# Order of issue in an attention network on one core: norms, weight loads, tail borders, and dense work against maxima within a unit

**Trace summary.** One profiled execution on the slowest core, in us unless ns is written; L12 is line 12 of the kernel. 1 busy time (PEld: TensorE's weight loads), 2 busy tenths in 40 slices (PEclk: granted clock), 3 DMA queues, 4 the chain that ended last, 5 costly groups with the idle time before them and its releaser, 6 DMA issues. The chain is left out here.

```text
span 5620.4 us, 72744 instructions
## 1 busy us (share of the span) xinstructions
PE 4657.5 (83%) x28170; PEld 1973.8 (35%) x28170; DVE 3006.0 (53%) x7312; ACT 2369.7 (42%) x3133; POOL 450.9 (8%) x1236
## 2 busy tenths in 40 slices
PE   1488889888888889898888888988888789895785
PEld 1123233232333335454333323323233254442453
DVE  3356565565565655453755656556565564552122
ACT  0265555555555422213555555655555512121110
POOL 3000000010000000010100000000000000001211
PEclk9699999999999878869999999989999888697898
DMA  4520211202102031302121120220211211312342
GB/s 151 224 70 1 64 44 40 64 15 70 47 24 78 5 73 38 73 18 64 43 55 51 28 70 9 56 82 2 64 45 44 43 49 31 75 33 92 92 100 77
DMA packets 241373, 324.43 MB, mean 58 GB/s; under 512 B 66263, under 2 KB 220995, under 8 KB 237712
## 3 DMA queue, kind: packets, MB, share of 16 engines
q1 hardware_dynamic: 220736, 257.36, 17.0%
q10 hardware_dynamic: 14160, 53.55, 2.7%
q0 software_dynamic: 6144, 9.02, 0.8%
HBM read 187.38 MB, written 136.84 MB: 58 GB/s over the span
## 5 line engine op out<-in xcount | busy, mean ns | idle before, releaser
L1085 ACT ACTIVATE E<-PS 128x768 f32<-128x768 f32 x2592 | 2027.6, 810 | 2099.4 <-PE PS L883 1590.7
L1250 DVE TENSOR_REDUCE MX<-PS 128x1 f32<-128x384 f32 x2304 | 1198.1, 550 | 665.7 <-PE PS L914 657.9
L897 PE MATMUL PS<-E,VV 128*32 128x384 f32 x10368 | 1183.6, 528 | 1.5 <-ACT E L1085 0.9
L914 PE MATMUL PS<-AK,AQ 64*128 64x384 f16 x2880 | 793.6, 354 | 324.6 <-DVE MX L1250 178.7
L883 PE MATMUL PS<-AQ,AK 64*128 64x384 f16 x2880 | 504.2, 349 | 78.2 <-ACT E L1085 29.5
L883 PE MATMUL PS<-CLR 64*128 64x384 f16 x2304 | 391.7, 339 | 42.4 <-DMA CLR<-scratch_PDI 29.9
L914 PEld LDWEIGHTS PS<-AK,AQ 64*128 64x128 f16 x2880 | 228.1, 97 | 551.0 <-DVE MX L1250 266.4
L1247 DVE TENSOR_REDUCE MX<-PS 128x3 f32<-128x384 f32 x576 | 301.6, 552 | 204.2 <-PE PS L921 140.4
L883 PEld LDWEIGHTS PS<-AQ,AK 64*128 64x128 f16 x2880 | 137.8, 94 | 756.7 <-ACT E L1085 350.0
L1271 DVE COPY OS<-PS 128x384 f32<-128x384 f32 x216 | 119.9, 555 | 503.3 <-PE PS L897 503.3
L897 PEld LDWEIGHTS PS<-E,VV 128*32 128x32 f32 x10368 | 215.2, 111 | 397.2 <-issue 387.4
(11 more groups left out here) (202 smaller groups left out, 4697.8 us busy)
## 6 DMA issues: line engine op xcount, KB each, us to landing
scratch_PDI<-PARTS SPq DMA_DIRECT2D x220, 288.0 KB, 3.4
CLR<-scratch_PDI SPq DMA_DIRECT2D x136, 192.0 KB, 3.7
scratch_XD<-DW ACTq DMA_DIRECT2D x12, 1914.0 KB, 27.9
DW<-scratch_XD SPq DMA_DIRECT2D x32, 576.0 KB, 6.6
AK<-scratch_PDI SPq DMA_DIRECT2D x80, 192.0 KB, 3.4
AQ<-scratch_PDI SPq DMA_DIRECT2D x80, 192.0 KB, 3.8
CLR<-scratch_PDI SPq DMA_DIRECT2D x136, 96.0 KB, 2.5
w<-in_W SPq DMA_DIRECT2D x16, 768.0 KB, 5.8
```

The costliest lines, as they stand in the source:

```text
L897: last = v.eng.matmul(PS[32 * j:32 * j + 32, AVB, 0:HALF], VV[:, v.attn, kt, (g * G + j) * (DH + 1):(g * G + j) * (DH + 1) + 32], half_of( ...
L914: last = v.eng.matmul(out, AQ[rows(par), pair, qt * P:(qt + 1) * P], AK[rows(par), pair, half * HALF:(half + 1) * HALF], start=True, stop= ...
L1085: v.inc(v.eng.activation(halves(exp_tile(u)), src, ACT.Exp, bias=bias, scale=scale), "e_act")
L1250: v.inc(dve.tensor_reduce(MX[:, half, h * NT + qt:h * NT + qt + 1], src, AX.X, ALU.max), "max_dve")
```

**Starting point.**

| what | value |
|---|---|
| time, median of 3 (range) | 5593.07 us (5585.86 to 5598.97) |
| the profiled execution | 5622.24 us, span 5620.4 us |
| granted TensorE clock, mean | 0.89 |
| TensorE matmuls (PE) busy | 4657.5 us, 83% |
| VectorE (DVE) busy | 3006.0 us, 53% |
| ScalarE (ACT) busy | 2369.7 us, 42% |
| GpSimd (POOL) busy | 450.9 us, 8% |

**Task.**

```python
for i in range(4):                      # 12 heads of 16 features
    q, k, v, c = (heads(x @ W[i] + b[i]) for W, b in ...)
    p1 = softmax(1 - cosine(c, c) + eye)
    p2 = softmax(q @ k.T / 4)
    ctx = (p1 / 2 + p2 / 2) @ v
    a1 = layer_norm(ctx @ Wo[i] + bo[i] + x)
    x = layer_norm(gelu(a1 @ Wi[i] + bi[i]) @ Wo2[i] + bo2[i] + a1)
h = h + x                                           # the layers of above, on a norm of h
h = h + layer_norm((relu(h @ W1 + b1) @ W2 + b2) @ Wo + bo)
h = h + out(softmax((q @ k.T + q @ rel_emb[clip(s - t)]) / 4) @ v)   # q, k, v of a norm of h: the tail attention
h = h + experts(layer_norm(h))                      # 8 experts, the best 2 of each token
```

**Modification.**

- Within a step the dense pieces now stand ahead of the maxima (and of the corrections of windows); before, they stood behind them.
- The maxima of a layer phase are spread at 1.5 in a unit instead of 1.42, from unit 10 on.
- In a norm, the aggregation on VectorE and the reciprocal root on GpSimd are placed in the same step, and the application 3.2 places later; before there were 0.6 places between the two and 1.0 behind them.
- The loads of a layer's weights are issued by SyncE instead of ScalarE.
- Tail phases start with six steps without maxima, in which the context's transposes and the output projection of the other batch stand; windows 0 and 1 are asked for up to 14 steps before the phase starts, where their buffers allow, and four corrections stand at fixed steps.
- The ends of the dense work move: 138 to 124 in the phase ahead of AT (B3), 92 to 94 and 88 to 92 in the tails.
- The two edge products of a relative window stand ahead of its middle product.

```diff
-DENSE_END = {"A0": 118, "B": 126, "A": 126, "B3": 138, "AT": 92, "BT": 88}
+DENSE_END = {"A0": 118, "B": 126, "A": 126, "B3": 124, "AT": 94, "BT": 92}
...
-    yield from (item(0, "ln_a", stage), gap(space), item(0, "ln_r", stage), gap(1.0))
+    yield from (item(0, "ln_a", stage), item(0, "ln_r", stage), gap(3.2))
...
+def begun_items(what, product):
+    for pair in range(3):
+        yield item(0, "addb", what, pair)
+    for half in range(2):
+        for c in range(2):
+            yield item(0, "xt", "CTX", c, half, 0)
     for t in range(NT):
+        yield item(0, product, t)
+
+
+def post_items(s, rest, tail):
+    if tail:
+        yield from (gap(4), *begun_items("bo", "yo"), gap(2))
+    else:
+        yield gap(3)
...
-FIX_AT = {0: 0, 8: 1, 32: 2, 56: 3, 96: 4, 104: 5}
+FIX_AT = {32: 2, 56: 3, 96: 4, 104: 5}
...
-    return attention_steps(runs, [], lambda u: 0 if u < 10 else (u - 9) * 1.42, 1)
+    return attention_steps(runs, [], lambda u: 0 if u < 10 else (u - 9) * 1.5, 1)
...
-    return attention_steps(runs, [2] * lead,
+    return attention_steps(runs, [0] * 6 + [2] * 32,
...
+LOADS = [(0, "ldq", g) for g in range(NG)]
+FIX = [(n, "fix", h) for h, n in enumerate((0, 0, 3, 5))]
...
-    "AT": (tail_steps(), [*load_items(True), *post_items(1, True), *tail_pre_items(1, 2)]),
-    "BT": (tail_steps(), [*load_items(True), *tail_post_items(0), *start_items(0), *pre_items(0, 2, True, False)]),
+    "AT": (tail_steps(), [*post_items(1, True, True), *tail_pre_items(1, 2)],
+           [(-14, "win", 0), (-14, "win", 1), *[(-8 + n, *fix) for n, *fix in FIX], *LOADS]),
+    "BT": (tail_steps(), [*tail_post_items(0, True), *start_items(0), *pre_items(0, 2, True, False)],
+           [(-10, "win", 1), (0, "ldq", 0), (0, "win", 0), *LOADS[1:], *[(5 + n, *fix) for n, *fix in FIX]]),
...
-                early[at + n] += [event for event in step if event[1] not in ("av", "evac")] + place[n]
+                behind_dense = [event for event in step if event[1] in ("max", "negmax", "fix")]
+                early[at + n] += [event for event in step if event[1] not in ("av", "evac", "max", "negmax", "fix")]
+                early[at + n] += place[n] + behind_dense
                 late[at + n] += [event for event in step if event[1] in ("av", "evac")]
...
-            for qt in (kt - 1, kt, kt + 1):
+            for qt in (kt - 1, kt + 1, kt):
...
-            elif event == "w_rest":
-                v.wait_ge("n2_h", 3)
-                act_load_rest(act, lambda ins: v.inc(ins, "w_rest", 16), v.phase.rest)
...
-                    v.wait_ge("sc_ps", 0, "xd_w0", 0, "xd_w1", 0, "xd_w2", 0)
+                    v.wait_ge("sc_ps", {"AT": (-72 * 4, -72), "BT": (0, -24)}[v.kind][g], "xd_w0", 0, "xd_w1", 0, "xd_w2", 0)
...
+            elif event == "w_rest":
+                v.wait_ge("n2_h", 3)
+                load_rest(sp, lambda ins: v.inc(ins, "w_rest", 16), v.phase.rest)
```

More of the change, by code:

```diff
@@ L113, in transpose_items @@
     yield gap(1.5)
[L116 to L124, removed]
+def begun_items(what, product):
     for pair in range(3):
-        yield from (item(0, "addb", "bo", pair), gap(0.5))
-    yield gap(1.5)
-    yield from transpose_items("CTX", 0)
+        yield item(0, "addb", what, pair)
+    for half in range(2):
+        for c in range(2):
+            yield item(0, "xt", "CTX", c, half, 0)
     for t in range(NT):
-        yield item(0.64, "yo", t)
+        yield item(0, product, t)
[5 more added lines that the diff above has]
+        for pair in range(3):
+            yield from (item(0, "addb", "bo", pair), gap(0.5))
+        yield gap(1.5)
+        yield from transpose_items("CTX", 0)
+        for t in range(NT):
+            yield item(0.64, "yo", t)
     yield from norm_items("n1", True)
@@ L242, in tail_pre_items, with tail_post_items @@
     yield item(0, "bs")
[L245 to L251, removed]
+def tail_post_items(s, tail):
+    if tail:
+        yield from (gap(4), *begun_items("out", "wo"), gap(2))
+    else:
+        yield gap(3)
+        for pair in range(3):
+            yield from (item(0, "addb", "out", pair), gap(0.5))
+        yield gap(1.5)
+        yield from transpose_items("CTX", 0)
+        for t in range(NT):
+            yield item(0.64, "wo", t)
     yield item(0, "h1out")
@@ L267, in layer_steps @@
            [(DOT, g, half) for g in range(NG) for half in range(2)]
-    return attention_steps(runs, [], lambda u: 0 if u < 10 else (u - 9) * 1.42, 1)
+    return attention_steps(runs, [], lambda u: 0 if u < 10 else (u - 9) * 1.5, 1)
 def tail_steps():
-    lead = 32
     runs = [(DOT, g, half) for g in range(NG) for half in range(2)]
-    return attention_steps(runs, [2] * lead,
+    return attention_steps(runs, [0] * 6 + [2] * 32,
                            lambda u: 64 + (2 * u if u < 16 else 32 if u < 29 else 32 + 3.5 * (u - 28)), 2)
@@ L345 @@
     read: tuple
+LOADS = [(0, "ldq", g) for g in range(NG)]
+FIX = [(n, "fix", h) for h, n in enumerate((0, 0, 3, 5))]
 ORDER = {
[L349 to L353, removed]
-    "AT": (tail_steps(), [*load_items(True), *post_items(1, True), *tail_pre_items(1, 2)]),
-    "BT": (tail_steps(), [*load_items(True), *tail_post_items(0), *start_items(0), *pre_items(0, 2, True, False)]),
-    "Z": ((), [gap(5), *tail_post_items(1)]),
+    "P": ((), [*start_items(0), *pre_items(0, 0, True, False)], []),
+    "A0": (layer_steps(), [*tail_post_items(1, False), *start_items(1), *pre_items(1, 2, True, True)], LOADS),
+    "B": (layer_steps(), [*post_items(0, False, False), *pre_items(0, 2, True, False)], LOADS),
+    "A": (layer_steps(), [*post_items(1, True, False), *pre_items(1, 2, True, True)], LOADS),
+    "B3": (layer_steps(), [*post_items(0, False, False), *tail_pre_items(0, 2)], LOADS),
+    "AT": (tail_steps(), [*post_items(1, True, True), *tail_pre_items(1, 2)],
+           [(-14, "win", 0), (-14, "win", 1), *[(-8 + n, *fix) for n, *fix in FIX], *LOADS]),
+    "BT": (tail_steps(), [*tail_post_items(0, True), *start_items(0), *pre_items(0, 2, True, False)],
+           [(-10, "win", 1), (0, "ldq", 0), (0, "win", 0), *LOADS[1:], *[(5 + n, *fix) for n, *fix in FIX]]),
+    "Z": ((), [gap(5), *tail_post_items(1, False)], []),
 }
@@ L437, in ordered @@
         for i, phase in enumerate(PHASES):
-            steps, dense = ORDER[phase.kind]
+            steps, dense, fixed = ORDER[phase.kind]
             cost = sum(item[0] for item in dense if item[0] is not None)
@@ L449, in ordered @@
                     x += c / rate
+            for n, *what in fixed:
+                if n < 0:
+                    early[at + n].append((i, *what))
+                else:
+                    place[n].append((i, *what))
             for n in range(max(len(steps), max(place) + 1)):
@@ L1085, in act_exp, with load_first @@
             v.inc(v.eng.activation(halves(exp_tile(u)), src, ACT.Exp, bias=bias, scale=scale), "e_act")
-        def act_load_first(eng, done, l):
+        def load_first(eng, done, l):
             done(eng.dma_start(Wqkcv[:], a["Wqkcv"][l]))
@@ L1091, in act_load_first, with load_rest @@
             done(eng.dma_start(brow[:, 0], a["brow"][l, 0].partition_broadcast(P)))
-        def act_load_rest(eng, done, l):
+        def load_rest(eng, done, l):
             done(eng.dma_start(Wo[:], a["Wo"][l]))
@@ L1612, in sp_event @@
                 v.inc(sp.dma_start(LG[v.phase.out], LGT[:]), "lg_out", 16)
+            elif event == "w_first":
+                v.wait_ge("vp_dve", 3, "cn_dve", 3, "f_act", 8)
+                load_first(sp, lambda ins: v.inc(ins, "w_first", 16), v.phase.first)
+            elif event == "w_rest":
+                v.wait_ge("n2_h", 3)
+                load_rest(sp, lambda ins: v.inc(ins, "w_rest", 16), v.phase.rest)
         with nc.Block() as block:
@@ L1625, in _ @@
                 at = views(book, act)
-                act_load_first(act, lambda ins: ins.then_inc(book.sem["w_first"], 16), 0)
-                act_load_rest(act, lambda ins: ins.then_inc(book.sem["w_rest"], 16), 0)
+                load_first(act, lambda ins: ins.then_inc(book.sem["w_first"], 16), 0)
+                load_rest(act, lambda ins: ins.then_inc(book.sem["w_rest"], 16), 0)
                 act.wait_ge(w_once, 16 * NW_ONCE)
```

**Forecast.** The prediction took TensorE, with matmuls busy for 83% of the span, to bound the kernel. Its terms summed as 35 + 40 + 20 + 20 + 5 = 120 us, giving 5475 us, between 5390 and 5580 us.

**After the run.** About level: a run takes 0.44% less time than it did.

| | before | after |
|---|---|---|
| time, median (range) | 5600.05 us (5574.51 to 5623.47) | 5572.84 us (5560.62 to 5585.33) |
| runs | 19 | 19 |
| the profiled execution | 5622.24 us, span 5620.4 us | 5562.83 us, span 5561.0 us |

The ratio after to before is 0.9956, 95% interval 0.9943 to 0.9969: about 27 us or 0.44% faster, where 120 us were forecast.

The account below looks back on a forecast made before the run.

Parts of the forecast that it names:

- the term for the ring of banks: Maxima (178.7 us) and context's transposes (54.2 us) wait for VectorE's reductions; new order mostly rotates the banks, gaining only 20 us.
- the weight loads' move: Issuing a layer's weight loads from SyncE takes nothing from the path, as ScalarE is busy for 42%.
- The tail borders: At four tail borders, earlier windows and output projection in empty steps save about 35 of 49.8 us waits, 40 of clock.
- The norms' longer distance: Transposes wait 34.1 us for the norms' last step; the longer distance should hide some 20 us of it.
- The scores' wait for bias rows in the layers: Earlier maxima bring about 5 of the 29.3 us that scores wait for their bias rows.
- The way to the other side that was named: Dense pieces ahead of maxima delay VectorE's reductions in every unit; 178.7 us doubles, kernel takes 5672 us; slower had chance 0.10.
- the likeliest case: Whole kernel at 5475 us; faster by over 0.2% had chance 0.84.

**Why the kernel gained 27 us and not 120.**

The main cause: two side effects of the change's own order took back most of what it gained. With both put right the kernel took 5465.8 us (ratio 0.9735), against 5572.8 us (0.9956) as changed; so they cost 0.0221 of the time, about 124 us. One is that VectorE's norm pieces came to stand ahead of the maxima that TensorE needs next; the other is that late loads came to stand ahead of bias rows in SyncE's queue.

- The failed step was the term for the ring of banks. The prediction said that dense pieces ahead of the maxima mostly rotate the same cycle of PSUM banks, and counted 20 us of gain; the new order within a step cost about 54 us instead. That step looked at TensorE and the banks alone. The static order is VectorE's too: norms' pieces that wait for GpSimd's roots came to stand ahead of the maxima. With the old order within a step put back the kernel took 5530 us (0.9859). With TensorE's sequence kept and only pieces without a matmul, most of them VectorE's, put behind the maxima it took 5518 us (0.9812), and a layer phase 221 instead of 225 us: the cost is VectorE's order, not TensorE's. What differs between these two runs is mainly the place of the dense matmuls, and 0.0047, about 26 us, speaks for having them first, though the intervals of the two overlap; for TensorE alone the 20 us may have been about right. The Trainium skill, in "PSUM — Partial Sum Buffer", section "Engine vs sequencer instructions", calls VectorE's queue strict FIFO; the trace agrees: VectorE stood idle for 2.16 us ahead of a norm's piece while the maxima behind it had their scores ready, and TensorE waited 3.62 us.
- The terms of the ring fell out otherwise than counted. The maxima's waits for the ring fell from 178.7 to 83.0 us and those of the attention's output for maxima from 54.2 to 0.9 us, but waits for the negated maxima rose from 6.1 to 77.6 us and for the output's copy from 22.2 to 47.9 us. Most of the first fall is not the new order's: with the old order within a step put back that wait was 97.0 us. The wider spread of the maxima and the norms' distance may both have brought it; no run tells them apart. Placing the transposes of the negated maxima two steps later took the 77.6 us away and no time (0.9953): they came back at the output's copy, 113.8 us.
- The prediction left out SyncE's queue in BT, the last phase of a tail, and with it the largest single loss. The dense work's new places in BT put all three groups of loads, of which the first waits for 48 units, ahead of the bias rows that the scores of the next unit need (before, only the first group stood there); TensorE waited 23.7 us at most, 47.0 us in both BT (18.4 before), and behind the first of these waits the granted clock was 0.57 for 20 us. With these loads behind the rows the kernel took 5517 us (0.9842), about 64 us less, and BT fell from 236 and 223 to 208 and 194 us. The prediction spoke of queues only in the weight loads' move, and judged that by ScalarE's busy share; the order within SyncE's queue was what mattered. No run gives the weight loads' move alone.
- The tail borders, forecast at 35 us of waits and 40 us of clock, may have given 56 of these 75 us: the wait of the first maxima fell by 30 us (49.8 to 19.7), and the phases that hold the borders (the two layer phases ahead of the tails, B3, and the two first phases of the tails, AT) are 56 us shorter together in the profiled executions, with the clock up from 0.64 to 0.86 and from 0.57 to 0.76 in two of three stretches. These phases also hold the rest of the change, so their 56 us are not the borders' alone. BT then gave back 42 us of it.
- The norms' longer distance took away about what was forecast. The row that was counted fell from 34.1 to 0.8 us, for 20 counted, but the same transposes' wait for the other tile of the norms' last step rose from 3.3 to 15.4 us, so 21 us went. With the old order within a step put back the two rows were 5.1 and 12.2 us, so this gain does not hang on that order. The scores' wait for bias rows in the layers fell from 29.3 to 3.9 us, for 5 counted, and to 2.1 us with the old order. How much of these waits came back as time, no run tells.
- What is left of the change without the two side effects is worth 148 us (0.0265), where the prediction counted 100 us outside the ring: the twelve layer phases are 82 us shorter than before, and the four phases that hold the borders 51 us.
- The way to the other side that was named, dense pieces that delay VectorE's reductions in every unit, came in part: the reductions were late, but behind VectorE's own norm pieces and not behind the dense matmuls, and the wait that was to double fell. It cost about 54 us instead of 179 and did not outweigh the gains. The range, 5390 to 5580 us, held the time, but that does not bear the sum out: two losses that it left out met gains larger than it counted, so the place inside the range is in part luck, and the likeliest case was 98 us off.

**What to carry to other kernels.**

Where one static list orders all engines, a move made for one engine moves the others' work too: read the new order of each queue and look in it for pieces that wait for a third engine or for a late unit and now stand ahead of what TensorE needs next. Judge a moved DMA by what it stands ahead of in its queue, not by how busy the queue is. A wait that vanishes from the table has gained nothing until the stretch around it is shorter; here 77.6 us of waits only moved to the next piece that needed VectorE.

**What the hardware showed.**

TensorE's busy time rose by 70.5 us (4657.5 to 4728.0 us) while the span fell by 59 us, with the same 28170 matmuls. The scores of the first softmax, before and then after (columns as in part 5 of the page: busy us, mean ns of one, idle before):

```profile
L883 PE MATMUL PS<-CLR 64*128 64x384 f16 x2304 | 391.7, 339 | 42.4 <-DMA CLR<-scratch_PDI 29.9
```

```profile
L905 PE MATMUL PS<-CLR 64*128 64x384 f16 x2304 | 446.8, 340 | 35.0 <-DMA CLR<-scratch_PDI 22.7
```

One of them lasts as long as ever, 339 and 340 ns; what changed is how many overlap. In the kernel before, the two heads' scores started within 50 ns of each other in 1051 of 1152 units; after, in 679, and in the other 473 the first started beside a maximum and the second at least 150 ns later. So busy time of matmuls is no measure of what is left: the kernel with VectorE's pieces behind is busy for 1214 us in six phases that take 1327 us, the one with the old order for 1188 us in 1332 us. The Trainium skill, in "Perfetto Trace Analysis", section "Identifying the Most-Contended Engine", says that TensorE's matmul busy share is no good measure of how close a kernel is to its limit, since pipelined instructions look smaller in the trace. The rows here agree that it misleads: of the last two kernels the one that is busy for longer takes less time.
